# Coupled attention in four steps with results two batches behind, and cross attention's keys and values as three fp32r products

**Profiler page.** One profiled execution on the slowest core, in us unless ns is written; L12 is line 12 of the kernel. 1 busy time (PEld: TensorE's weight loads), 2 busy tenths in 40 slices (PEclk: granted clock), 3 DMA queues, 4 the chain that ended last, 5 costly groups with the idle time before them and its releaser, 6 DMA issues. The chain is left out here.

```text
span 2535.6 us, 47865 instructions
## 1 busy us (share of the span) xinstructions
PE 2269.8 (90%) x15451; PEld 1853.6 (73%) x15451; DVE 1701.2 (67%) x4282; ACT 1306.0 (52%) x3186; POOL 510.4 (20%) x399
## 2 busy tenths in 40 slices
PE   8789999859999977888699999889999999999995
PEld 5567777748999855555477777668888888888884
DVE  2466677755888755666467767677777867777665
ACT  3266666745666624444266667644444444444441
POOL 3200000011111142222200000003333333333333
PEclk9899999979999978889799999999999999999998
DMA  3065655323766411000165566222323233322222
GB/s 112 7 158 117 130 121 113 76 77 103 224 202 212 148 51 34 0 0 0 42 148 122 118 130 127 66 77 95 107 78 111 89 96 106 94 90 92 72 74 72
DMA packets 201754, 246.48 MB, mean 97 GB/s; under 512 B 58481, under 2 KB 176706, under 8 KB 201602
## 3 DMA queue, kind: packets, MB, share of 16 engines
q1 hardware_dynamic: 198050, 235.37, 35.4%
q0 software_dynamic: 3552, 9.18, 1.2%
HBM read 202.95 MB, written 41.55 MB: 96 GB/s over the span
## 5 line engine op out<-in xcount | busy, mean ns | idle before, releaser
L827 ACT ACTIVATE cross_pr<-cross_sc,cross_mn 112x375 f32<-112x375 f32 x512 | 310.4, 606 | 232.4 <-DVE cross_mn L917 231.5
L917 DVE CUSTOM_DVE_ANT_0 cross_sc<-cross_ps,cross_masked 112x375 f32<-112x375 f32 x512 | 273.0, 543 | 177.4 <-PE cross_ps L715 156.1
L2327 POOL TENSOR_TENSOR switch_gl<-switch_gb,switch_gh 128x896 fp32r<-128x896 f32 x128 | 270.8, 2116 | 574.4 <-ACT switch_gh L2508 574.4
L723 PE MATMUL cross_ps<-all_ident,cross_pr 112*125 112x112 f32 x1536 | 256.6, 276 | 23.6 <-DVE cross_pt L924 22.3
L2564 DVE SCALAR_TENSOR_TENSOR switch_vt<-switch_ps,switch_chosen,switch_vt 112x128 f32<-112x128 f32 x512 | 144.1, 344 | 191.5 <-PE switch_ps L106 186.9
L723 PEld LDWEIGHTS cross_ps<-all_ident,cross_pr 112*125 112x125 f32 x1536 | 234.7, 190 | 44.1 <-DVE cross_pt L924 26.6
L715 PE MATMUL cross_ps<-cross_k,cross_q 96*112 96x376 f32 x512 | 223.0, 436 | 15.3 <-DMA cross_k<-cross_k_dram 10.9
L104 PE MATMUL switch_ps<-switch_vw,switchgates_xh 128*112 128x512 f32 x512 | 209.0, 408 | 4.9 <-ACT switch_vt L2487 4.9
L104 PE MATMUL switch_ps<-switch_gh,switch_ow 128*128 128x448 f32 x512 | 192.4, 376 | 18.5 <-POOL switch_gl L2327 17.2
L106 PE MATMUL switch_ps<-switch_vw,switchgates_xl 128*112 128x512 f32 x512 | 202.4, 395 | 0.0
L105 PE MATMUL switch_ps<-switch_vw,switchgates_xh 128*112 128x512 f32 x512 | 201.7, 394 | 0.0
(11 more groups left out here) (386 smaller groups left out, 5561.0 us busy)
## 6 DMA issues: line engine op xcount, KB each, us to landing
switch_gb<-switch_gt_rows SPq DMA_DIRECT2D x128, 448.0 KB, 3.6
experts_w_raw<-in_L_ffn_w_dram SPq DMA_DIRECT2D x42, 1024.0 KB, 5.5
cross_k<-cross_k_dram SPq DMA_DIRECT2D x96, 375.0 KB, 8.2
cross_k_dram<-cross_ks SPq DMA_DIRECT2D x32, 750.0 KB, 4.6
all_place<-in_ctx_dram SPq DMA_DIRECT2D x32, 375.0 KB
cross_q<-cross_q_dram SPq DMA_DIRECT2D x192, 56.0 KB, 4.4
all_place<-in_L_ffn_v_w_dram SPq DMA_DIRECT2D x16, 512.0 KB, 6.2
all_place<-in_L_ffn_o_w_dram SPq DMA_DIRECT2D x8, 1024.0 KB, 7.3
```

The costliest lines, as they stand in the source:

```text
L723: last = nc.tensor.transpose(ps[0:KP, TURNED + h % 2, t * T:(t + 1) * T], pr[:, h % NB, t * KP:(t + 1) * KP], ident[0:T, 0:T])
L827: nc.scalar.activation(pr[:, h % NB, :], sc[:, h % NB, :], ACT.Exp, bias=mn[parity][:, h:h + 1], scale=-1.0, accum_out=rs[parity][:, h:h + ...
L917: nc.vector.tensor_tensor_reduce(out=sc[:, h % NB, :], in0=ps[0:T, SCORES + h % 2, 0:S2], in1=mask_of[:], scale=-0.25, scalar=3e38, op0=AL ...
L2327: pool.tensor_tensor(gl[u % 2][:], gb[u % RING][:], gh[u % 2][:].bitcast(F32), ALU.subtract)\
```

**Starting point.**

| what | value |
|---|---|
| median of 3 runs | 2536.01 us (2535.88 to 2540.05) |
| the profiled execution | 2537.32 us, span 2535.6 us |
| first cross stage, about 130 to 520 us | TensorE busy 350.2 of 390.0 us |
| experts, about 520 to 950 us | TensorE busy 381.0 of 430.0 us |
| coupled stage, about 974 to 1222 us | TensorE busy 200.4 of 248.0 us |
| second cross stage, taken at 1260 to 1560 us | TensorE busy 274.6 of 300.0 us |
| switch stage, from about 1620 us | TensorE busy 865.8 of 915.0 us |

**Computes.**

```python
def _L1_attn_ref(x, Wq, bq, Wk, bk, Wv, bv, Wo, bo, J_attn, lambda_attn):
    H, D = 16, 16
    Q, K, V = split_heads(x @ Wq.T + bq), split_heads(x @ Wk.T + bk), split_heads(x @ Wv.T + bv)
    attn_scores = jnp.einsum('bhid,bhjd->bhij', Q, K) / scale
    QJ = jnp.einsum('bhid,hde->bhie', jnp.tanh(Q), J_attn)
    attn_scores = attn_scores + lambda_attn * jnp.einsum('bhie,bhje->bhij', QJ, jnp.tanh(K))
    attn_probs = jax.nn.softmax(attn_scores, axis=-1)
    out = jnp.einsum('bhij,bhjd->bhid', attn_probs, V)
    return out @ Wo.T + bo

def _L1_xattn_ref(x, memory, memory_padding_mask, W_q, b_q, W_kv, b_kv, W_o, b_o):
    q, kv = x @ W_q + b_q, memory @ W_kv + b_kv
    k, v = kv[..., :D], kv[..., D:]
    scores = jnp.einsum('bhqd,bhkd->bhqk', heads(q), heads(k)) * (1.0 / np.sqrt(HD))
    A = jax.nn.softmax(masked(scores), axis=-1)
    return merge(jnp.einsum('bhqk,bhkd->bhqd', A, heads(v))) @ W_o + b_o

# each sublayer: x = layernorm(x + sublayer(x)); the order is
# decay attention, cross attention, experts, coupled attention, cross attention, switch heads
```

**Modification.** In the cross stages the weights of keys and values and the turned context are each held as two fp32r tiles, a rounded high part and the rest (low). Each matmul becomes three (high by high, high by low, low by high, the helper `split_product`). ScalarE writes the high part of the context, VectorE now the low part, and the order of VectorE's units changes. The memsets of GpSimd at the start of the stage stand in another order, and the weights are copied and split there.

In the coupled stage the tokens' copy `xs` has two buffers. The value tile gets a column of ones for each head, so that the product with the values yields the row sums; VectorE's row sums are gone. The masked keys are made in two halves. The output projection, statistics, normalisation and transposition of a batch are done two batches later, spread over four steps, and the normalised tokens are turned in the bank of the values. The diff, cut to its core:

```diff
-        wt = [s.sb(f"w{n}", [P, DC, D]) for n in range(4)]
-        w = [wt[n] if transposed[n] else wraw[:, n] for n in range(4)]
+        wt = {n: s.sb(f"w{n}", [P, DC, D]) for n in (QW, OW)}
+        w = {n: wt[n] if transposed[n] else wraw[:, n] for n in (QW, OW)}
+
+        split = {n: [s.sb(f"w{n}_{part}", [P, DC, D], F32R) for part in ("high", "low")] for n in (KW, VW)}
+        cx = [s.sb(f"cx_{part}", [P, DC, KEYS], F32R) for part in ("high", "low")]
...
-            if u in (C0, C1):
-                engine.wait_ge(f_act, act_count(g, u))
-            else:
-                engine.wait_ge(f_dve, dve_count(g, u))
+            engine.wait_ge(f_dve, dve_count(g, u))
...
+            if not biases:
+                pool.memset(qk_bias[:], 0.0)
+                pool.memset(v_bias[:], 0.0)
+                pool.memset(o_bias[:], 0.0)
+            pool.memset(half[:], -0.5).then_inc(const_ready, 1)
+            for part in cx:
+                last = pool.memset(part[:, :, S2:].bitcast(F32), 0.0)
+            last.then_inc(cx_zero, 1)
...
-                        last = nc.tensor.matmul(bank[0:KP, 0:D], cx[:, k, t * KP:(t + 1) * KP], w[VW][:, k, :],
-                                                start=k == 0, stop=k == DC - 1)
+                        last = split_product(nc, bank[0:KP, 0:D], [a[:, k, t * KP:(t + 1) * KP] for a in cx],
+                                             [a[:, k, :] for a in split[VW]], k == 0, k == DC - 1)
...
-                        pe.wait_ge(f_act, act_count(g, C1))
+                        pe.wait_ge(f_dve, dve_count(g, C1))
                     for k in range(DC):
-                        last = nc.tensor.matmul(bank[:, 0:S2], w[KW][:, k, (u - K0) * P:(u - K0 + 1) * P], cx[:, k, :],
-                                                start=k == 0, stop=k == DC - 1)
+                        last = split_product(nc, bank[:, 0:KEYS], [a[:, k, (u - K0) * P:(u - K0 + 1) * P] for a in split[KW]],
+                                             [a[:, k, :] for a in cx], k == 0, k == DC - 1)
...
-            turned = [n for n in range(4) if transposed[n]]
-            for i, n in enumerate(turned):
-                act.wait_ge(w_turned, i + 1)
-                nc.scalar.copy(w[n][:].rearrange("p a b -> p (a b)"), ps[:, n, :]).then_inc(w_ready, 1)
+            if not all(transposed):
+                act.wait_ge(w_loaded, 16 * 4)
+            for n in w_copied:
+                if transposed[n]:
+                    act.wait_ge(w_turned, turned_count(n))
+                to = split[n][0] if n in split else w[n]
+                nc.scalar.copy(to[:].rearrange("p a b -> p (a b)"), raw_weights(n)).then_inc(w_ready, 1)
...
+            for n in split:
+                dve.wait_ge(w_ready, w_copied.index(n) + 1)
+                nc.vector.tensor_sub(split[n][1][:].rearrange("p a b -> p (a b)"), raw_weights(n),
+                                     split[n][0][:].bitcast(F32).rearrange("p a b -> p (a b)")).then_inc(w_low, 1)
...
-                    if u == Q:
+                    if u in (C0, C1):
+                        last = nc.vector.tensor_sub(cx[1][:, u - C0, 0:S2], bank[:, 0:S2],
+                                                    cx[0][:, u - C0, 0:S2].bitcast(F32))
+                    elif u == Q:
...
-            FRONT_AT = {5: V0, 6: V1, 7: V2, 11: Q, 13: K0, 15: K1}
+            FRONT_AT = {4: V0, 5: V1, 6: V2, 8: C0, 9: C1, 11: Q, 13: K0, 15: K1}
...
-        xs = s.sb("xs", [P, DC, T])
+        xs = [s.sb(f"xs{b}", [P, DC, T]) for b in range(2)]
...
+                c.link(pool.memset(vv[b][:], 0.0))
+                last = pool.memset(vv[b][:, :, HD:HD + 1], 1.0)
...
+            def masked_keys(b, parity, m):
+
+                if m == 0:
+                    pool.wait_ge(ks_ready, b + 1)
+                whole = [P, 2, GH, T]
+                pool.tensor_tensor(km[parity][:, m], qk[parity][:, 1, m].unsqueeze(2).broadcast_to(whole),
                                    head_mask[:, 0, :].unsqueeze(1).unsqueeze(3).broadcast_to(whole), ALU.mult).then_inc(k_ready, 1)
 
             def batch(b, parity, before, last):
                 if not last:
-                    masked_keys(b + 1, 1 - parity)
-                if before:
-                    normalise(b - 1)
+                    masked_keys(b + 1, 1 - parity, 0)
+                if before == 2:
+                    root(b - 2)
+                if not last:
+                    masked_keys(b + 1, 1 - parity, 1)
+                if before == 2:
+                    store(b - 2)
...
+            def turn_normed(b):
+
+                pe.wait_ge(xn_ready, b + 1)
+                pe.wait_ge(v_ready, min(b + 3, B) if isinstance(b, int) else b + 3)
...
             def steps(b, parity, before, last):
-
-
-                for g in range(G):
-                    scores(b, parity, g)
-                    if g >= 1:
-                        turn(b, g - 1)
-                    elif before:
-                        turn(b - 1, G - 1)
-                    if g == 0:
-                        if before == 2:
-                            tail(b - 2, 3)
-                        if before:
-                            values(b - 1, 1 - parity, G - 2)
-                        if not last:
-                            front(b + 1, 1 - parity, 0, (0,))
-                        if before:
-                            values(b - 1, 1 - parity, G - 1)
-                        if not last:
-                            front(b + 1, 1 - parity, 0, (1,))
-                    else:
-                        if not last and g < 3:
-                            front(b + 1, 1 - parity, g)
-                        if g >= 2:
-                            values(b, parity, g - 2)
-                        if before:
-                            tail(b - 1, g - 1)
+                scores(b, parity, 0)
+                if before:
+                    turn(b - 1, G - 1)
+                if not last:
+                    queries_keys(b + 1, 1 - parity)
+                if before:
+                    values(b - 1, 1 - parity, G - 2)
+
+                scores(b, parity, 1)
+                turn(b, 0)
+                if before:
+                    values(b - 1, 1 - parity, G - 1)
+                if before == 2:
+                    output(b - 2)
+
+                scores(b, parity, 2)
+                turn(b, 1)
+                if before:
+                    turn_columns(b - 1)
+                values(b, parity, 0)
+                if not last:
+                    turn_tanh(b + 1)
+
+                scores(b, parity, 3)
+                turn(b, 2)
+                if before == 2:
+                    turn_normed(b - 2)
+                values(b, parity, 1)
+                if before:
+                    turn_tokens(b - 1)
+                if not last:
+                    make_values(b + 1, 1 - parity)
...
             def batch(b, parity, before, last):
-                for g in range(G):
-                    if not last and g == 0:
-                        front(b + 1, 1 - parity, 0)
-                    exponent(b, g)
-                    if g >= 1:
-                        evacuate(b, g - 1)
-                    elif before:
-                        evacuate(b - 1, G - 1)
-                    if g == 0 and before == 2:
-                        tail(b - 2, 2)
-                    if g == 0 and before:
-                        tail(b - 1, 0)
-                    if not last:
-                        for u in ((), (1,), (3,), ())[g]:
-                            front(b + 1, 1 - parity, u)
-                    if before and g == 2:
-                        tail(b - 1, 1)
-
-            for u in (0, 1, 3):
-                front(0, 0, u)
+                if before:
+                    evacuate(b - 1, G - 1)
+                if before == 2:
+                    copy_output(b - 2)
+                exponent(b, 0)
+
+                evacuate(b, 0)
+                exponent(b, 1)
+                if not last:
+                    tanh(b + 1, 1 - parity)
+
+                if before:
+                    copy_columns(b - 1)
+                evacuate(b, 1)
+                exponent(b, 2)
+                if not last:
+                    turned_tanh(b + 1, 1 - parity)
+
+                evacuate(b, 2)
+                if before == 2:
+                    copy_normed(b - 2)
+                exponent(b, 3)
+                if not last and not (isinstance(b, int) and b == B - 2):
+                    copy_tokens(b + 2, parity)
...
-            def total(b, parity, g):
-                dve.wait_ge(exped, b * G + g + 1)
-                nc.vector.reduce_sum(rs[parity][:, g * GH:(g + 1) * GH], pr[:, g % NB], axis=AX.X).then_inc(summed, 1)
...
+            def divide(b, ch):
+                dve.wait_ge(t1_done, b + 1)
+                turned = ps[0:T, TAIL, :].rearrange("p (h e) -> p h e", e=32)
+                ch.link(nc.vector.reciprocal(ri[:], turned[:, :, HD]))
```

(205 more changed lines are left out.)

119 lines of the change are left out of this document (32 added, 87 removed).

**After the run.** Run time went down by 3.8%.

| | before | after |
|---|---|---|
| median | 2535.95 us | 2438.07 us (2437.14 to 2438.68, 4 runs) |
| ratio after to before | | 0.9617 (95% interval 0.9594 to 0.964) |
| span of the profiled execution | 2535.6 us | 2435.9 us |
| first cross stage, first turned context to the experts' first fp32r product | 405.0 us | 387.3 us |
| experts, to the first projection of the coupled stage | 433.2 us | 430.9 us |

The kernel is 97.9 us faster. By stages the coupled one gives 54.9 us and the two cross stages 17.7 and 24.0 us; what the change doesn't touch moves by under 3 us.

The account below looks back on a forecast made before the run. The prediction took TensorE to bound both the coupled and cross stages. From 2536 us it took 32 for the coupled stage, 24 for the fp32r products and 2 for earlier stage starts: 2478 us, range 2448 to 2510 us.

Parts of the forecast that it names:

- TensorE's own work stays: Coupled stage: the change leaves TensorE's work as it was, 200.4 us busy of 248 us, and removes only idle time.
- 35 us of idle time: Coupled stage: some 2.2 us less per batch, taken from TensorE's 47.6 us idle.
- 3 us of drain: Coupled stage: a few us more at the stage's end, where two batches drain, leaving 32 us net.
- 25.4 us of waits before the normalised tokens: Coupled stage: part of TensorE's 47.6 us idle, before the transposition that waits for VectorE near each batch's head.
- 24 us from the fp32r products: Cross stages: saving from making key and value matmuls fp32r, 0.75 us for each of 32 batches.
- 2 us from an earlier start of the stages: Cross stages: a further 2 us saved because the stages start earlier.
- 0.75 us per batch: Cross stages: saving taken per batch after weight loads eat about half and VectorE gets two more subtractions.
- the computed 1.6 us: Cross stages: most that two key and three value units save per batch, if the weight loads hide.
- 0.36 was read from the means: Cross stages: ns per fp32r column, from record means of 372 ns at 448 columns and 395 at 512.
- aren't the bound: Coupled stage: dropping VectorE's row sums, 39.1 us of busy time, frees VectorE's order but removes no bound.
- The rival: Cross stages: fp32r records cost 0.77 ns per column, adding 69 us and ending at 2573 us; slower given 0.08.

**Why the kernel got faster, and where the prediction missed.**

The forecast was 2478 us with a range down to 2448; the kernel takes 2438.07 us where it took 2535.95. The direction was right, and both places gave more than was forecast: 57.7 us in the coupled stage against 32, 40.6 us in the cross stages against 26.

**The main cause of the gain is the new order of the coupled stage.** With that stage changed alone the kernel took 2478.63 us against 2536.32, so it brings 57.7 of the 97.9 us. The results of a batch are finished two batches later, so TensorE no longer meets the transposition of the normalised tokens before they exist; those waits, 22.9 us, are gone from the trace. That is half of it: TensorE's idle time in the stage fell from 49.7 to 22.9 us. The other half, 29.0 us of busy time (212.5 to 183.5), is TensorE's clock, granted at 0.88 before and 0.99 after, with the same work to do in 1415 and 1416 records. Two runs show that the clock followed the gaps. With unread matmuls put in the gaps of the kernel before, the clock rose to 0.99 and the kernel became 17.3 us faster although it did more. With ScalarE's copy of the result columns moved later in the changed kernel, so that a gap per batch grew from 1.3 to 2.6 us, the clock fell to 0.81 and the kernel lost 55.0 us: 21.0 us are the longer waits, and TensorE's busy time for the same work grew by 35.5 us. The Trainium skill's page "TensorE: Matmul & The Clock Gate", section "A second HAM failure mode: psum-queue depth-cycling", tells of short idles between groups of matmuls that make the clock go to and fro between its two levels; the traces here agree: in the kernel before no listed wait of this stage is longer than 2.0 us, and its clock falls to 0.50 eleven times, for 3 to 7 us each; in the changed kernel it does so once.

**Step that failed, coupled stage: "TensorE's own work stays", so 35 us of idle time less 3 us of drain, 32 us.** The prediction let the gain be idle time alone. The work did stay, but not its time. The prediction quoted the clock of 0.88 and gave it no price. Idle time was even overrated, at 35 us against 26.8, since a new wait for ScalarE's copy of the result columns took 18.5 us. The missing term of 29.0 us outweighed that. The prediction also set 25.4 us of waits before the normalised tokens beside the 47.6 us idle of its stretch; the 25.4 us are those of the whole span, and in the stretch they were 20.8.

**Step that failed, cross stages: one saving was missing and the other too large.** The prediction had 24 us from the fp32r products (each fp32 matmul of keys and values made three) and 2 us from an earlier start of the stages. The cross changes as a whole brought 40.6 us. Most of that is one line of the diff that the prediction didn't price: VectorE adds the bias of the value units one head earlier. On the kernel before, with nothing else changed, this alone gave 30.4 us (2505.88 us); taken out of the changed kernel it cost 29.4 us (2467.51 us). Before, VectorE idled until the scores of head 5 and only then freed the bank for which TensorE's third value unit waited.

The fp32r products brought 11.1 us where 24 were forecast. The prediction took what each unit of matmuls saves, 0.75 us per batch, as saved by the kernel. The units themselves save 0.56 to 0.86 us per batch by the timeline. That 0.75 lies between is in part luck: half of the computed 1.6 us was taken off for weight loads, which hide, and a column costs 0.46 ns from start to start where 0.36 was read from the means. But of that only 0.45 us reaches the batch (22.63 to 22.18 us, 12.6 us over some 28 full batches of both stages), because the two key units give nothing. From the queries unit to the transposition of the normalised tokens, a stretch that holds both key units, a batch takes 8.63 us with plain fp32 and 8.63 us with fp32r; the gain lies in the rest, with the three value units, 14.00 and 13.55 us. Here are the two transpositions that follow the key units, with only VectorE's order moved and plain fp32 matmuls, and then in the changed kernel:

```profile
1331.59 0.58 PE L723 MATMUL cross_ps<-all_ident,cross_pr 112*125 112x112 f32 x3 [0.41 <-DVE cross_pt L924]
...
1334.21 0.41 PE L761 MATMUL cross_ps<-all_ident,cross_xn 112*128 112x112 f32 x2
```

```profile
1318.17 0.58 PE L736 MATMUL cross_ps<-all_ident,cross_pr 112*125 112x112 f32 x3 [0.64 <-DVE cross_pt L946]
...
1320.80 0.41 PE L774 MATMUL cross_ps<-all_ident,cross_xn 112*128 112x112 f32 x2 [0.37 <-DVE cross_xn L965]
```

TensorE comes earlier and waits longer for VectorE, whose chain there is the same in both kernels: it starts with a head's scores, at 1328.26 and at 1314.85, and ends the copy for the first of these transpositions 3.27 us later (1331.53 and 1318.12). In the first cross stage the two kinds of wait grow by 3.5 us (10.8 to 14.3) and 5.0 us (2.5 to 7.5), in the second by 3.0 and 4.8 us. VectorE's new subtractions for the low part of the context, 64 of 544 ns, are not what TensorE waits for there: they are done before that chain begins, and in 13 batches of the second cross stage VectorE stands idle between them and it for 1.0 to 1.2 us, here for 1.20:

```profile
1312.23 0.54 DVE L920 TENSOR_TENSOR cross_cx_low<-cross_ps,cross_cx_high 128x375 fp32r<-128x375 f32 x1
...
1314.85 0.55 DVE L939 CUSTOM_DVE_ANT_0 cross_sc<-cross_ps,cross_masked 112x375 f32<-112x375 f32 x1 [1.20 <-PE cross_ps L728]
```

This is read from the traces; no run changed the key units alone. The forecast's 2 us from an earlier start of the stages weren't there: from the start of the stage to the first score the first cross stage took 21.2 us before and 23.2 us after, the second 25.7 and 23.7 us, which cancels.

**Step that held:** VectorE's row sums of the softmax "aren't the bound". Put back into the changed kernel's coupled stage, where nothing reads them, the 64 reductions made it 3.8 us slower (2441.86 us).

**The rival** for a slower kernel, fp32r records that cost their full mean of 0.77 ns per column, is refuted by records of 376 columns that start 0.17 us apart, 0.46 ns per column. A record's mean holds a fixed part that overlaps with the next one.

**What to carry to other kernels.**

Where the granted clock of a stretch is under 1, price it beside the idle time. Busy time times the missing share is a first estimate, here 212.5 x 0.12 = 25 us; 29.0 us came back, beside 26.8 us of idle time, once the longest waits were gone. Read every edit of an engine's order in a diff, also a one-line one: an engine that reads a shared bank one step late stalls the producer two steps on, by more than the list of waits shows (5.5 us listed, some 15 us got back per stage). And a shorter unit pays only where its own engine sets the pace: two key units gave 0.16 us each back to waits for VectorE, whose chain behind the scores stayed as long as it was.

**What was unexpected of the hardware.**

In the coupled stage before, with waits of 0.5 to 2.0 us that add up to some 3 us per batch of 17 us, TensorE's clock fell to 0.50 eleven times, for 3 to 7 us each, and had a mean of 0.88. One wait of 1.3 us per batch of 13 us left the mean at 0.99, one of 2.6 us brought it to 0.81. In the kernel before with its longest wait filled by matmuls and 31.2 us idle in shorter ones, it was 0.99 too. So one copy of 0.5 us, issued two instructions later, cost 55 us over the 16 batches, and four matmuls per batch that nobody reads made a kernel 17.3 us faster.
